# ScalarE writes the residual into the cleared PSUM bank in place of VectorE's adds

**Trace summary.** The page is one execution under the profiler, slowest core; times in us unless marked ns, Lnnn a source line. Parts: engine busy times, 40 slices in busy tenths (PEclk is TensorE's granted clock), DMA queues, the critical chain, the costliest instruction groups (busy, mean ns, idle before and its releaser), DMA issues.

```text
span 345.0 us, 5376 instructions; the slowest of 8 cores (339.5 to 345.0 us)
## 1 busy us (share of the span) xinstructions
PE 294.4 (85%) x1913; PEld 228.3 (66%) x1913; DVE 212.7 (62%) x552; ACT 160.1 (46%) x334; POOL 136.9 (40%) x96
## 2 busy tenths in 40 slices
PE   1056768998998979999988999999899997899996
PEld 0022544687976767677665899997674774478885
DVE  5848993668875852524277877777696596353121
ACT  0475554243312437653662455554323456175742
POOL 2001075004710252500274598884423700049980
PEclk9998995699999989999999899999998999999999
DMA  6999854081600000000042476438045000368400
GB/s 172 233 289 333 290 150 142 2 245 38 189 4 2 0 0 2 0 3 1 17 124 55 127 210 203 117 99 305 1 130 237 0 2 0 97 270 279 181 0 15
DMA packets 13566, 39.38 MB, mean 114 GB/s; under 512 B 2603, under 2 KB 4139, under 8 KB 13323
## 3 DMA queue, kind: packets, MB, share of 16 engines
q1 hardware_dynamic: 13539, 39.04, 36.5%
HBM read 38.90 MB, written 0.13 MB: 113 GB/s over the span
## 4 chain that ended last, share of the span: by engine, by line
PE 67%; DVE 18%; DMA 4%; issue 4%; ACT 3%; POOL 3%; SPq 1%; DVEq 0%; POOLq 0%
PE ps L955 14%; PE ps L967 8%; PE ps L1219 7%; DMA big<-in_w2T 4%; PE ps L1235 4%; PE ps L1060 4%; PE ps L778 3%; PE ps L1104 2%; PE ps L1143 2%; PE ps L1093 2%; PE ps L1079 2%; PE ps L1131 2%; PE ps L1020 2%; PE ps L1040 1%; DVE h_hi L1656 1%
## 5 line engine op out<-in xcount | busy, mean ns | idle before, releaser
L423 POOL TENSOR_TENSOR rounded<-raw,rounded 128x768 fp32r<-128x768 f32 (+1 forms) x43 | 74.0, 1735 | 76.8 <-ACT rounded L500 54.4
L955 PE MATMUL ps<-x_hi,rounded 128*128 128x256 f32 x312 | 52.1, 290 | 1.2 <-POOL rounded L423 0.7
L955 PEld LDWEIGHTS ps<-x_hi,rounded 128*128 128x128 f32 x312 | 43.0, 192 | 2.1 <-POOL rounded L423 1.0
L500 ACT CAST rounded<-raw 128x768 fp32r<-128x768 f32 (+1 forms) x43 | 33.6, 795 | 18.4 <-PE ps L967 16.0
L416 POOL TENSOR_TENSOR rstd<-rtmp,neghalf 128x2 f32<-128x2 f32 (+1 forms) x10 | 7.4, 738 | 79.4 <-DVE rtmp L1275 55.9
L778 PE MATMUL ps<-zero,ident 128*128 128x512 bf16 x141 | 34.9, 402 | 0.0
L967 PE MATMUL ps<-rounded,h_hi 128*128 128x256 f32 x172 | 29.4, 294 | 4.0 <-DVE h_hi L1656 3.8
L604 ACT ACTIVATE small<-ps 128x256 f32<-128x256 f32 x43 | 16.5, 384 | 35.1 <-PE ps L955 35.1
L955 PE MATMUL ps<-x_lo,rounded 128*128 128x256 f32 x156 | 31.7, 285 | 0.0
L967 PEld LDWEIGHTS ps<-rounded,h_hi 128*128 128x128 f32 x172 | 23.9, 194 | 6.7 <-DVE h_hi L1656 6.2
L1650 DVE TENSOR_TENSOR small<-ps,small 128x256 f32<-128x256 f32 x43 | 18.1, 421 | 15.5 <-ACT small L604 9.7
(11 more groups left out here) (310 smaller groups left out, 614.5 us busy)
## 6 DMA issues: line engine op xcount, KB each, us to landing
raw<-in_moe_w SPq DMA_DIRECT2D x35, 384.0 KB, 3.7
big<-in_moe_w SPq DMA_DIRECT2D x10, 768.0 KB, 7.5
raw<-in_moe_w SPq DMA_DIRECT2D x6, 768.0 KB, 7.2
big<-in_Wo SPq DMA_DIRECT2D x1, 2048.0 KB, 16.5
raw<-in_moe_w SPq DMA_DIRECT2D x8, 256.0 KB, 2.6
big<-in_WuqT SPq DMA_DIRECT2D x1, 768.0 KB, 12.2
big<-in_w1T SPq DMA_DIRECT2D x1, 704.0 KB, 7.2
big<-in_w3T SPq DMA_DIRECT2D x1, 704.0 KB, 10.3
```

Of the source, the lines that this page charges most:

```text
L423: G.tensor_tensor(w_lo[n % SPLIT][:, 0:width], raw[:, n % RAW, 0:width], w_hi[n % SPLIT][:, 0:width].bitcast(F32), ALU.subtract).then_inc( ...
L500: A.copy(w_hi[n % SPLIT][:, 0:width], raw[:, n % RAW, 0:width]).then_inc(sem("w_hi_made"), 1)
L955: ins = pe.matmul(ps[:, c % GU, j * T:(j + 1) * T], w[j][:, k, :], v[:, k, :], start=(i == 0), stop=(i == len(passes) - 1))
```

**Timings so far.**

- time, median of 3 (lowest to highest): 345.4 us (345.12 to 347.63)
- the profiled execution's own time: 346.82 us
- its span, slowest core (core 2): 345.0 us
- spans of all cores: 339.5 to 345.0 us
- busy: PE, DVE, ACT, POOL: 294.4, 212.7, 160.1, 136.9 us
- chain that ended last, by engine: PE 67%, DVE 18%, DMA 4%, issue 4%, ACT 3%, POOL 3%
- granted TensorE clock, 171 to 176 us and 239 to 244.5 us: 1.00
- granted TensorE clock, 247 to 260 us (moe3): 1.00
- granted TensorE clock, 261 to 264 us (first 7 idle products before attn3, 0.43 us apart): 0.51
- granted TensorE clock, 264 to 267.4 us (the other idle products, fourteen in 2.9 us by their weight loads): 1.00
- attn3: third quad of heads, scores (L1143) start: 281.30 us

**Reference program.**

```python
x = x + _L0_xattn_ref(_layernorm(x, axis=-1), ctx_2048)          # fp8 products
x = x + _L0_ffn_ref(_layernorm(x, axis=-1), ...)                 # ternary ffn
x = x + _L1_xattn_ref(_layernorm(x, axis=-1), ctx_2048, mask)    # attn1
x = x + _L1_ffn_ref(_layernorm(x, axis=-1), ...)                 # moe1: 8 experts, top 2
x = x + _L2_xattn_ref(_layernorm(x, axis=-1), ctx_2048, ...)     # attn2: 16 heads, latent
x = x + _L2_ffn_ref(_layernorm(x, axis=-1), ...)                 # moe2: 32 experts
x = x + _L3_xattn_ref(_layernorm(x, axis=-1), tokens, ctx_2048, ctx_2048, ctx_2048)  # moe3: 4 experts by token
x = x + _L3_ffn_ref(_layernorm(x, axis=-1), ...)                 # rmsnorm, attn3, rmsnorm, moe4: 8 experts, top 2
```

**Modification.** The adds on VectorE go. Bank 7 is cleared earlier, ScalarE copies x into it (`seed`), and the products accumulate on that. After attn2 the bank is neither cleared nor seeded again until attn3: it carries x through moe2 and moe3, whose logits (moe2) move to bank 4, and two of the copies back to x go. For moe4 the normalization reads bank 7 and ScalarE keeps a copy of the bank before the router's logits overwrite it. The numbers of idle products are lowered.

```diff
--- before.py
+++ after.py
@@ -91,9 +91,11 @@
 PAIRED = {"moe1": 0}
 PAIRED["moe2"] = PAIRED["moe1"] + -(-MOES["moe1"]["N"] // 2)
 PAIRED["moe3"] = PAIRED["moe2"] + -(-MOES["moe2"]["N"] // 2)
-SAVED = {n: i for i, n in enumerate(("attn1", "moe1", "attn2", "moe2", "moe3", "ln3"))}
-IDLE = {"ffn0": (5, 22), "moe1": (1, 6), "attn2": (3, 16), "moe2": (3, 16), "moe3": (3, 16), "attn3": (3, 22),
-        "moe4": (3, 12), "hidden rows": (5, 10), "first scores": (0, 11), "routing": (6, 10)}
+SAVED = {n: i for i, n in enumerate(("attn1", "moe1", "attn2", "ln3"))}
+SEEDED = {n: i for i, n in enumerate(("moe1", "moe2", "moe4"))}
+LOGITS_BANK = {"moe1": 7, "moe2": 4, "moe4": 7}
+IDLE = {"ffn0": (5, 22), "moe1": (1, 6), "attn2": (3, 13), "moe2": (3, 13), "moe3": (3, 13), "attn3": (3, 18),
+        "moe4": (3, 10), "hidden rows": (5, 10), "first scores": (0, 11), "routing": (6, 10)}
 ROUTED = {n: i for i, n in enumerate(("moe1", "moe2", "moe4"))}
 
 
@@ -512,6 +514,11 @@
                     ins = A.copy(x[:, t, :], residual(name, t))
                 ins.then_inc(sem("x_saved"), 1)
 
+            def seed(name, to, src):
+
+                act.wait_ge(sem("bank7_cleared"), SEEDED[name] + 1)
+                A.copy(to, src).then_inc(sem("bank7_seeded"), 1)
+
             def split_xT(name, tiles=NT):
 
                 act.wait_ge(sem("xn_turned"), KD * TURNED[name] + KD)
@@ -598,6 +605,8 @@
                 for c in range(m["N"]):
                     if TURN_CW.get(name) == c:
                         turn_back_cw(name)
+                        if name == "moe1":
+                            seed("moe1", ps[:, 7, :].rearrange("p (t d) -> p t d", d=D), x[:, :, :])
                     act.wait_ge(sem("gu_ready"), m["first"] + c + 1)
                     if c >= GU:
                         act.wait_ge(sem("v_made"), m["first"] + c - GU + 1)
@@ -648,6 +657,8 @@
             for i in range(QUADS + 3):
                 if 0 <= i - 3 < QUADS:
                     move_spread2(i - 3)
+                if i == Y_FROM:
+                    seed("moe2", ps[:, 7, :].rearrange("p (t d) -> p t d", d=D), x[:, :, :])
                 if SHARE_FROM <= i - 2 < QUADS:
                     move_turned2(i - 2)
                 if i < QUADS:
@@ -670,13 +681,11 @@
             high_parts(m2["first"] + SPLIT_AHEAD - 1)
             act.wait_ge(sem("q_filled"), len(ALL_FILLS))
             A.copy(owners2, owner[:, :].unsqueeze(2).to_broadcast([P, 32, MOES["moe2"]["F"]])).then_inc(sem("owners2_made"), 1)
-            save_x("moe2")
             move_xnT("moe2")
             split_xT("moe2")
             route_exp("moe2", 32)
             moe_silu("moe2")
             high_parts(MOES["moe3"]["first"] + SPLIT)
-            save_x("moe3")
             split_xT("moe3")
             moe_silu("moe3")
 
@@ -735,12 +744,16 @@
                 if p + 1 == QUADS3 - 1:
                     exp3(p + 1)
                 move_turned3(p)
+                if p == 0:
+                    seed("moe4", ps[:, 7, 0:D], xl[:, 0, :])
                 if 2 <= p + 1 < QUADS3 - 1:
                     exp3(p + 1)
             move_o3(QUADS3 - 2)
             move_o3(QUADS3 - 1)
 
 
+            act.wait_ge(sem("xn_ready"), NORMED["moe4"] + 1)
+            A.copy(xl[:, 0, :], ps[:, 7, 0:D]).then_inc(sem("xl_kept"), 1)
             move_xnT("moe4", 1)
             split_xT("moe4", 1)
             route_exp("moe4", E4, 1)
@@ -931,9 +944,14 @@
                     pe.wait_ge(sem("x_saved"), SAVED[name] + 1)
                 for t in range(tiles):
                     for k in range(KD):
-                        ins = pe.matmul(ps[:, 7, t * E_:(t + 1) * E_], xnT[:, k, t * P:(t + 1) * P], w[:, k, :],
+                        ins = pe.matmul(ps[:, LOGITS_BANK[name], t * E_:(t + 1) * E_], xnT[:, k, t * P:(t + 1) * P], w[:, k, :],
                                         start=(k == 0), stop=(k == KD - 1))
                 ins.then_inc(sem("logits_ready"), 1)
+
+            def clear_bank7(columns=2 * D):
+
+                pe.matmul(ps[:, 7, 0:columns], ones16[:, :], zero16[0:1, 0:columns], start=True, stop=False,
+                          skip_group_check=True).then_inc(sem("bank7_cleared"), 1)
 
             def moe_matmuls(name):
 
@@ -970,7 +988,8 @@
 
                 pe.wait_ge(sem("x_hi_dve"), MIXED[name] + 1)
                 pe.wait_ge(sem("x_hi_act"), MIXED[name] + 1)
-                pe.wait_ge(sem("x_saved"), SAVED[name] + 1)
+                if name in SAVED:
+                    pe.wait_ge(sem("x_saved"), SAVED[name] + 1)
                 for c in range(START[name]):
                     if TURN_CW.get(name) == c:
                         if name == "moe2":
@@ -978,10 +997,13 @@
                         turn_cw(name)
                         if name == "moe2":
                             spread_cw(name, 0)
+                        else:
+                            clear_bank7()
                     gate_up(c)
                 for i in range(1 if name == "moe2" else 0, 2):
                     spread_cw(name, i)
-                pe.matmul(ps[:, 7, :], ones16[:, :], zero16[0:1, :], start=True, stop=False, skip_group_check=True)
+                if name == "moe1":
+                    pe.wait_ge(sem("bank7_seeded"), SEEDED["moe1"] + 1)
                 for c in range(m["N"]):
                     if 2 <= later_pair(c) < pairs(name):
                         spread_cw(name, later_pair(c))
@@ -1045,6 +1067,9 @@
             for i in range(QUADS + 4):
                 if 0 <= i - 3 < QUADS:
                     spread_inverse2(i - 3)
+                if i == Y_FROM:
+                    pe.wait_ge(sem("q_fill_read"), len(ALL_FILLS))
+                    clear_bank7()
                 if i < QUADS:
                     tt, g = i % 2, i // 2
                     if i == 1:
@@ -1094,8 +1119,7 @@
                     ins.then_inc(sem("attn_o_done"), 1)
 
                 if i == Y_FROM:
-                    pe.wait_ge(sem("q_fill_read"), len(ALL_FILLS))
-                    pe.matmul(ps[:, 7, :], ones16[:, :], zero16[0:1, :], start=True, stop=False, skip_group_check=True)
+                    pe.wait_ge(sem("bank7_seeded"), SEEDED["moe2"] + 1)
                 for p in range(i - 3) if i == Y_FROM else range(i - 4, i - 3):
                     if i >= Y_FROM and p < QUADS:
                         tt = p % 2
@@ -1171,11 +1195,7 @@
 
                 pe.wait_ge(sem("attn_et_act"), QUADS + p + 1)
                 pe.wait_ge(sem("attn3_et_dve"), p + 1)
-                if p == 0:
-
-                    pe.wait_ge(sem("attn3_k_moved"), QUADS3)
-                    pe.matmul(ps[:, 7, 0:D], ones16[:, :], zero16[0:1, 0:D], start=True, stop=False, skip_group_check=True)
-                else:
+                if p:
                     pe.wait_ge(sem("attn3_oT_ready"), p)
                 for h in range(4):
                     for c in range(KD):
@@ -1186,6 +1206,8 @@
             def project3(p):
 
                 pe.wait_ge(sem("attn3_oT_ready"), p + 1)
+                if p == 0:
+                    pe.wait_ge(sem("bank7_seeded"), SEEDED["moe4"] + 1)
                 pe.matmul(ps[:, 7, 0:D], o3T[p % 2], Wo3[:, p, :], start=False, stop=False, skip_group_check=True
                           ).then_inc(sem("attn3_y_ready"), 1)
 
@@ -1196,6 +1218,9 @@
             queries_keys(3)
             for i in range(2, QUADS3 + 2):
                 turn_probs3(i - 2)
+                if i == 2:
+                    pe.wait_ge(sem("attn3_k_moved"), QUADS3)
+                    clear_bank7(D)
                 if i < QUADS3:
                     scores3(i)
                     outputs3(i - 2)
@@ -1208,6 +1233,7 @@
 
             idle_products("moe4")
             turn_xn("moe4", 1)
+            pe.wait_ge(sem("xl_kept"), 1)
             router("moe4", router4, E4, 1)
 
             def gate_up4(u):
@@ -1300,13 +1326,6 @@
                 if before:
                     dve.wait_ge(sem("x_saved"), before)
 
-            def add_x(name):
-
-                wait_saved(name)
-                for t in range(NT):
-                    ch.do(V.tensor_tensor(residual(name, t), residual(name, t), x[:, t, :], ALU.add))
-                ch.sync()
-
             def layernorm(name):
 
                 def src(t):
@@ -1572,7 +1591,7 @@
 
             def logits_in_bank(name, E_, n):
                 dve.wait_ge(sem("logits_ready"), ROUTED[name] + 1)
-                return ps[:, 7, 0:n * E_].rearrange("p (t e) -> p t e", e=E_)
+                return ps[:, LOGITS_BANK[name], 0:n * E_].rearrange("p (t e) -> p t e", e=E_)
 
             def route_top2(name, n=NT):
 
@@ -1671,7 +1690,6 @@
             moe_hidden("moe1")
 
 
-            add_x("attn2")
             layernorm("attn2")
             move_xnT("attn2")
 
@@ -1751,7 +1769,6 @@
                     dve.wait_ge(sem("attn_o_done"), p - 1)
```

(18 more changed lines are left out.)

**After the run.** The kernel now needs 1.1% less time.

The changed kernel takes 0.9892 of the time of before (95% interval 0.9867 to 0.9917). All ratios here leave out the executions in which the cores of one die showed a lower clock and took longer; the medians of all 14 runs of each kernel, those included, are 343.07 us against 347.24 us. On the 345.4 us of before that is 341.7 us, 3.7 us less (2.9 to 4.6), where 342.3 us was forecast.

What follows compares the result with a forecast made beforehand. The prediction took a serial chain through TensorE and VectorE, with the residual adds on it, as the bound. 2.4 + 0.85 + 0.46 - 0.4 - 0.2 = 3.1 us saved gives 342.3 us, 8 in 10 between 340.8 and 344.0.

Steps and rivals of the forecast that it cites:

- 0.80 us for each of three boundaries: Ends of moe1, attn2 and moe2: without the two adds each boundary saves 0.80 us, 2.4 us in all.
- 0.85 us ahead of attn3, from four idle products fewer: End of moe3: 18 idle products instead of 22 free TensorE about 0.85 us earlier, worth 0.85 us.
- 0.46 us ahead of moe4: Before moe4: one add of 0.42 us goes, with its gap 0.46 us saved.
- Minus 0.4 us for the clear in attn3: attn3: bank 7's clear waits for the last key copy, scores come 0.4 to 0.6 us late; 0.4 us lost.
- Up to minus 0.2 us for the clear in moe1: moe1: the clear moved forward delays the first weighted products by up to 0.2 us.
- The seeds and moe2's logits in another bank cost nothing: Three seeds (0.37 or about 0.6 us) fall into idle stretches of ScalarE; moe2's logits in bank 4 cost nothing.
- The clock: Shorter fills leave TensorE at the lower clock as moe2, moe3, attn3 begin: about 2 us each, near 348.3 us; held unlikely.

**Why the prediction was right, and which of its terms were off.**

The forecast was 342.3 us, from 3.1 us saved; the measured ratio of 0.9892 (0.9867 to 0.9917) makes it 341.7 us. The main cause is the one named: VectorE's residual adds stood on the serial chain between TensorE's last product of a stage and the statistics, and they are gone. With only the eight adds of x left out of the kernel before (and fewer idle products, the "fills" that keep TensorE busy while it waits), the stages moe1, attn2, moe2 and moe3 lost 0.80, 0.81, 0.79 and 0.76 us on cores with an undisturbed clock, and the time fell to 0.9916; with only the shorter fills, and the adds kept, no stage changed by more than 0.04 us and the ratio was 1.0023 (0.9984 to 1.0063).

That the total came so near is in part luck. The steady part of the gain is 2.6 us, 0.5 us less than the forecast, and a lower loss to the clock, which the forecast had not counted, made up for it. A gain of over 1%, as measured, had been given a chance of 0.36, less than the 0.60 for a time within 1%.

- **0.80 us for each of three boundaries: right.** Two adds of 0.38 us and a gap, between rows that both lie on the chain. The two adds put back as work ahead of attn2's statistics or moe2's made the stage before 0.79 and 0.85 us longer.
- **0.85 us ahead of attn3, from four idle products fewer: the right size, by a step that holds on some cores only.** The forecast read the fill of 22 products as the last to end, from a core whose clock was 0.51 during that fill. On such cores it is so, and still is with 18 products: from the start of the fill to the turn of the normalized rows it took 6.20 us on that core, and 5.27 us on a core of the changed kernel whose clock was low there. On cores at the full clock the normalized rows end last: they are turned 4.47 us behind the start of the statistics in both kernels, and what these cores gained is the add itself, 0.81 us from the fill's start to the turn. The stage that ends there, moe3, fell by 0.68 us in this profile, and by 0.64 to 0.79 us over the profiles with the same code in it; no run shows where the difference goes. With the old fills put back the changed kernel lost only 0.03 us in attn3, and 0.3 us in all.
- **0.46 us ahead of moe4: right.** With attn3's clear out of the way, attn3 took 35.14 us against 35.61 us before.
- **Minus 0.4 us for the clear in attn3: right in place, but it is 0.54 us.** The forecast had the scores come 0.4 to 0.6 us late and a part of that pass down the chain. The clear waits 0.51 us for the last key copy and takes 0.2 us, with the scores behind it, which start 0.71 us later (1.81 us behind the start of the turn ahead of them, against 1.10 us). The clear's own time is saved again behind the scores, where it stood before. Put back there it gave 0.54 us (35.68 to 35.14 us). It cancels the add saved ahead of moe4.
- **Up to minus 0.2 us for the clear in moe1: too small, it is 0.45 us.** The clear was priced as one short product. But it was moved from ahead of a wait of 0.91 us into a stretch where TensorE runs without a gap, and there the next products start 0.53 us after the transpositions of the weights, against 0.09 us before. Put back behind the spread, together with the seed (ScalarE's copy of x into the bank) that follows it, it gave 0.45 us (34.37 to 33.92 us). That the clear and not the seed costs this is read from the rows: the seed ended at 75.12 us, and the weighing at 76.29 us waited for TensorE's spread.
- **The seeds and moe2's logits in another bank cost nothing: right.** ScalarE's writes of 0.59 to 0.61 us (512 columns) and 0.40 us (256) end before the products that need them; with the clears late, moe1 takes 33.92 us with the seed, and 33.92 us in the kernel that has neither seed nor adds. For moe2 the same two numbers are 66.07 us with the logits in bank 4 and 66.09 us with them in bank 7 (the kernel without adds). The Trainium skill (PSUM — Partial Sum Buffer, The four PSUM rules) says that writes of ScalarE leave a bank's written bits as they are, and that a product adds where an earlier product set them. The order of the rows agrees: the product with zeros at 74.00 us, ScalarE's write at 74.51 us, the first accumulating product at 77.78 us. No run here leaves the clear out, and its place is what remains to be paid.
- **The clock: left out of the sum, and feared on one side only.** The forecast feared that shorter fills lose the clock when moe2, moe3 and attn3 begin. At the boundary before attn3 the low clock was met on 4 of 8 cores before and on 3 of 8 after, and no stage of the changed kernel lost the 2 us feared. Averaged over the runs, the granted clock was slightly lower with the shorter fills (0.970 against 0.972 before, 0.974 to 0.977 against 0.978 with the change); that the fills do this is suggested and not shown. What moved was the clock in moe2: with the adds ahead of moe2's statistics, it fell to 0.50 behind the router's wait on 12 of 24 profiled cores (6 of 8 before, 4 of 8 with shorter fills, 2 of 8 with the adds put back as work there alone); without them on 0 of 40 (five kernels, one of them with the long fills). A fall cost 1.1 to 1.2 us on its core before (66.88 to some 68.05 us), and 0.7 to 2.7 us over all profiles. In the two profiles that makes moe2's mean over the cores 0.85 us less beyond the add.

The steady part, from the smallest stage times of either profile, is 0.35 + 0.82 + 0.81 + 0.68 - 0.07 + 0.02 = 2.6 us for moe1, attn2, moe2, moe3, attn3 and moe4, below the 2.9 us that the interval begins with. The forecast had 3.1 us, since it priced the two clears 0.4 us too low together and moe3's end 0.17 us higher than this profile has it. Over all the runs compared, the mean of the eight cores' spans fell by 3.1 us (341.1 to 338.0 us), so on the average core some 0.5 us comes on top of the steady part; the profiles have 0.9 us.

That the longer boundary brings the fall in moe2 about is supported by the run with the adds put back there (2 of 8 cores), the one with them at attn2's boundary (0 of 8), and the count over all profiles. The cores of one execution needn't be independent, and such counts scatter: inside attn2 a like fall of some 1.6 us was met on 4 of 8 cores before, on 5 after, and on 2 to 7 in the other profiles, with no clear tie to any add (18 of 24 with adds ahead of attn2's statistics, 22 of 40 without). By what rule the clock falls, and why half of the cores are spared, stays open, and so does the share of it in the measured 3.7 us of the slowest core.

**What to carry to other kernels.**

Removing an elementwise step between the last product and the first statistics of a serial stage gave its full length plus its gap here. Shortening the idle products that covered it gave 0.3 us more on undisturbed stages, and nothing that whole runs could tell, so that is worth a run of its own. What replaces the step is to be placed with the same care: the clear and the seed belong into a wait of their engine (0.45 and 0.54 us were paid for two clears moved out of one, 1 us of the 3.6 us that the adds had taken). And compare stages core by core, from statistics to statistics: a cause of 0.5 us that whole runs can't tell is known to about 0.1 us there.

**What the runs showed of the hardware that was not expected.**

- A 0.80 us shorter boundary goes with another granted clock some 16 us later: 12 of 24 cores at 0.50 with the adds at moe2's boundary, 0 of 40 without. Either group holds kernels with the longer and with the shorter fills. Which of the cores it meets, and by what rule, is open.
- Beside 1.00 and 0.50 the records show a stretch at 0.81, as in core 6 of the changed kernel in moe2; the columns are those of the other windows.

```profile
201.70:203.70 2.00, 2.00 (x17) 1.93 (x16) 1.34 (x4) 1.22 (x2) 1.43 (x2) 0.81 0.47 176
```

  TensorE is busy throughout, and had been; moe2 took 66.88 us there against 66.07. It is met before and after the change: in moe2 on two cores of either profile, so it cancels there, but in moe4 on four cores before and two after, where it makes the 0.4 us between the means.
- A product of one row with 512 columns of zeros cost TensorE 0.44 to 0.47 us of its stream in moe1, where it had no gap, in place of the 0.2 us priced for it.
